# First steps of two Mamba scans and of a mixture of experts: small preparations moved between engines, first weights split in parts

**Profile.** How to read it: one execution, slowest core, us unless ns; L and a number is a source line. 1 busy time by engine, 2 the same in 40 slices (tenths; PEclk the granted TensorE clock), 3 DMA queues, 4 the chain that set the end, 5 groups by cost and what they waited for, 6 DMA issues and landing times. The chain is left out here.

```text
span 3915.8 us, 68396 instructions
## 1 busy us (share of the span) xinstructions
PE 3604.8 (92%) x20846; PEld 2970.9 (76%) x20848; DVE 2434.0 (62%) x4784; ACT 1883.1 (48%) x3420; POOL 2224.8 (57%) x1638
## 2 busy tenths in 40 slices
PE   8699979999999999999684999999979889999998
PEld 8466668888888888888453777777779767777776
DVE  6488844344443444443586777777755567777776
ACT  1478733333333333333345666666633465555554
POOL 2588837666666766665313555555558745554554
PEclk9899989999999999999656999999999989999999
DMA  9133332222222222221471111111146511111111
GB/s 313 50 97 110 100 94 53 51 45 52 55 54 43 54 50 43 64 32 26 124 238 53 56 54 56 60 55 59 40 151 210 160 45 55 54 55 59 56 49 38
DMA packets 299344, 304.92 MB, mean 78 GB/s; under 512 B 108584, under 2 KB 250090, under 8 KB 298980
## 3 DMA queue, kind: packets, MB, share of 16 engines
q1 hardware_dynamic: 177684, 244.16, 20.3%
q0 software_dynamic: 119808, 54.68, 7.6%
q10 hardware_dynamic: 1616, 3.15, 0.3%
HBM read 163.33 MB, written 137.89 MB: 77 GB/s over the span
## 5 line engine op out<-in xcount | busy, mean ns | idle before, releaser
L1203 POOL TENSOR_TENSOR m_ht_lo<-m_act,m_ht_hi 128x492 fp32r<-128x492 f32 x320 | 431.8, 1349 | 319.9 <-DVE m_ht_hi L1143 319.9
L1149 DVE SCALAR_TENSOR_TENSOR m_prod<-m_pH,m_cols,m_gate 128x492 f32<-128x492 f32 x320 | 233.5, 730 | 532.7 <-ACT m_gate L1252 416.2
L1218 POOL DMA_INDIRECT dram_res<-mf_decay_all,m_to_row x160 | 385.6, 2410 | 133.9 <-issue 82.4
L1252 ACT ACTIVATE m_gate<-m_pG,m_gate_bias 128x492 f32<-128x492 f32 x320 | 215.0, 672 | 484.2 <-PE m_pG L1323 480.7
L1342 PE MATMUL m_pO<-m_w_hi,m_ht_hi 128*123 128x256 f32 x1280 | 361.7, 283 | 1.5 <-issue 1.3
L1342 PE MATMUL m_pO<-m_w_lo,m_ht_hi 128*123 128x256 f32 x1280 | 359.4, 281 | 0.0
L1342 PE MATMUL m_pO<-m_w_hi,m_ht_lo 128*123 128x256 f32 x1280 | 359.0, 280 | 0.0
L2026 POOL TENSOR_TENSOR mb_seg_hi<-mb_da_hi,mb_upto 128x1024 fp32r<-128x1024 f32 x64 | 121.0, 1890 | 344.5 <-DVE mb_yz L2155 335.4
L2026 POOL TENSOR_TENSOR mf_seg_hi<-mf_da_hi,mf_upto 128x1024 fp32r<-128x1024 f32 x64 | 121.0, 1890 | 327.3 <-DVE mf_yz L2155 320.6
L1323 PE MATMUL m_pH<-m_xt_hi,m_w_hi 128*128 128x492 f32 x640 | 249.2, 389 | 6.7 <-issue 6.7
L1323 PE MATMUL m_pG<-m_xt_hi,m_w_hi 128*128 128x492 f32 x640 | 248.9, 389 | 0.0
(11 more groups left out here) (485 smaller groups left out, 11037.5 us busy)
## 6 DMA issues: line engine op xcount, KB each, us to landing
m_raw<-in_w_experts SPq DMA_DIRECT2D x32, 768.0 KB, 5.2
dram_buf<-mf_decay_all SPq DMA_DIRECT2D x41, 487.5 KB, 9.4
m_x_in<-dram_buf SPq DMA_DIRECT2D x40, 455.0 KB
dram_xt<-c_xt SPq DMA_DIRECT2D x32, 512.0 KB, 3.1
mf_xt<-dram_xt SPq DMA_DIRECT2D x64, 256.0 KB
mb_xt<-dram_xt SPq DMA_DIRECT2D x64, 256.0 KB, 2.6
dram_buf<-mf_decay_all SPq DMA_DIRECT2D x32, 320.0 KB
n_x_in<-in_x SPq DMA_DIRECT2D x16, 512.0 KB, 8.2
```

The lines of the kernel that those rows point to most:

```text
L1149: v.scalar_tensor_tensor(out=prod[hc % 2][:], in0=pH[hc % 2][:], scalar=cols[:, 0, bass.ds(e, 1), hc:hc + 1].rearrange("p o c -> p (o c)") ...
L1203: p.tensor_tensor(ht[1][:, hc, :], act_f[hc % 2][:], ht[0][:, hc, :].bitcast(F32), ALU.subtract).then_inc(h_low.sem, 1)
L1218: pool.indirect_dma_start(res0[:, :], bass.IndirectOffsetOnAxis(ap=to_row[0:GP, it.lane % HELD, t:t + 1], axis=0), scaled_out[it.s][0:GP, ...
L1252: a.activation(gate[hc % 2][:], pG[hc % 2][:], ACT.Identity, bias=gate_bias[u][:, hc:hc + 1]).then_inc(gated.sem, 1)
```

**Timings so far.**

| | before |
|---|---|
| time, median of 3 (lowest to highest) | 3922.25 us (3922.17 to 3926.52) |
| the profiled execution: time, span | 3917.47 us, 3915.8 us |
| busy share of the span: TensorE, VectorE, ScalarE, GpSimd | 92%, 62%, 48%, 57% |
| mean granted TensorE clock | 0.954 |
| first instruction of the forward scan | 2086.03 us |
| first loads of the experts | 2875.84 us |
| first instruction of the backward scan | 3112.81 us |

**Reference program.**

```python
def _mamba2(x, in_w, conv_w, conv_b, dt_bias, A_log, Dp, norm_w, out_w):
    zxbcdt = x @ in_w.T
    z = zxbcdt[..., :D_INNER]
    xBC = zxbcdt[..., D_INNER:D_INNER + CONV_DIM]
    dt = jax.nn.softplus(zxbcdt[..., D_INNER + CONV_DIM:] + dt_bias)
    xBC = jax.nn.silu(_dconv(xBC, conv_w, conv_b))
    xh = xBC[..., :D_INNER].reshape(Bsz, L, NHEADS, HEADDIM)
    Bm = xBC[..., D_INNER:D_INNER + D_STATE]
    Cm = xBC[..., D_INNER + D_STATE:]
    A = -jnp.exp(A_log)
    # scan over tokens: S = S * exp(dt A) + (dt x) B ; y = S C
    y = _ssd(dt, A, xh, Bm, Cm) + Dp[None, None, :, None] * xh
    y = y.reshape(Bsz, L, D_INNER) * jax.nn.silu(z)
    y = y * jax.lax.rsqrt(jnp.mean(y * y, -1, keepdims=True) + EPS) * norm_w
    return y @ out_w.T
...
# experts of the second layer, C = 320 rows of each of the 32 experts
g = jnp.einsum('ech,ehf->ecf', buf, w_gate)
u = jnp.einsum('ech,ehf->ecf', buf, w_up)
y = jnp.einsum('ecf,efh->ech', jax.nn.silu(g) * u, w_down)
```

**Modification.** In each scan: ScalarE writes the fades of the whole straight into `whole2`, by four exponentials of 64 x 128 from PSUM in place of one of 128 x 512, and VectorE's four copies go; the sum against `past` comes first of the three. `skip_c` is filled in ScalarE's first part, and `skip_d` is made by one GpSimd multiplication in place of four of ScalarE. `ow_n` is made by one GpSimd multiplication in place of four of ScalarE; its rounding on ScalarE and its low part on GpSimd come one step later. Of `u`, GpSimd zeroes only the columns that the first halo copy reads, and it zeroes `state` between the first and the second part of the weights. In the experts, the first expert's three weights are loaded, cast and split one after the other, and TensorE waits for each where it needs it.

```diff
@@ -1642,6 +1642,15 @@
         up = Steps(sem("up"), 2); silu = Steps(sem("silu"), 2); mul = Steps(sem("mul"), 2)
         h_high = Steps(sem("h_high"), 2); h_low = Steps(sem("h_low"), 2)
         down = Steps(sem("down"), 2); kept = Steps(sem("kept"), 2)
+        first_loaded, first_high, first_low = [sem(f"first_loaded{n}") for n in range(3)], sem("first_high"), sem("first_low")
+
+        def first(it):
+            return isinstance(it.g, int) and it.g == 0
+
+        def loaded(it):
+
+            return it.turn * 16 + (16 if it.lane else 0)
+
         with nc.Block() as block:
             @block.sync
             def _(sp):
@@ -1649,6 +1658,11 @@
                     e = it.g if isinstance(it.g, int) else sp.snap(it.g)
                     sp.wait_ge(w_low.sem, w_low.at(it.g - 4))
                     Carrier.carry(sp)
+                    if first(it):
+
+                        for n in range(3):
+                            sp.dma_start(raw[0][:, n], weights[0, n].rearrange("(k p) f -> p k f", p=P)).then_inc(first_loaded[n], 16)
+                        return
                     sp.dma_start(raw[it.lane][:], weights[bass.ds(e, 1)].rearrange("o w (k p) f -> p (o w) k f", p=P)).then_inc(w_loaded[it.lane], 16)
 
                 def load_rows(it):
@@ -1678,7 +1692,14 @@
                 v = nc.vector
 
                 def weights_high(it):
-                    dve.wait_ge(w_loaded[it.lane], it.turn * 16 + 16)
+                    if first(it):
+                        for n in range(3):
+                            dve.wait_ge(first_loaded[n], 16)
+                            v.tensor_copy(w[0][0][:, n], raw[0][:, n]).then_inc(first_high, 1)
+                        dve.wait_ge(first_high, 3)
+                        dve.sem_inc(w_high.sem, 1)
+                        return
+                    dve.wait_ge(w_loaded[it.lane], loaded(it))
                     dve.wait_ge(down.sem, down.at(it.g - 4))
                     v.tensor_copy(w[0][it.lane][:], raw[it.lane][:]).then_inc(w_high.sem, 1)
 
@@ -1709,6 +1730,13 @@
                 p = nc.gpsimd
 
                 def split(it):
+                    if first(it):
+                        for n in range(3):
+                            pool.wait_ge(first_high, n + 1)
+                            p.tensor_tensor(w[1][0][:, n], raw[0][:, n], w[0][0][:, n].bitcast(F32), ALU.subtract).then_inc(first_low, 1)
+                        pool.wait_ge(first_low, 3)
+                        pool.sem_inc(w_low.sem, 1)
+                        return
                     pool.wait_ge(w_high.sem, w_high.at(it.g))
                     p.tensor_tensor(w[1][it.lane][:], raw[it.lane][:], w[0][it.lane][:].bitcast(F32), ALU.subtract).then_inc(w_low.sem, 1)
 
@@ -1763,11 +1791,14 @@
                         i.then_inc(turned.sem, 1)
 
                 def up_products(it):
-                    pe.wait_ge(w_low.sem, w_low.at(it.g))
+                    if not first(it):
+                        pe.wait_ge(w_low.sem, w_low.at(it.g))
                     pe.wait_ge(x_low.sem, x_low.at(it.g))
                     for f in range(KD):
                         pe.wait_ge(mul.sem, mul.at(it.g - 1, f + 1))
                         for n_w, bank in ((0, pG), (1, pU)):
+                            if first(it) and f == 0:
+                                pe.wait_ge(first_low, n_w + 1)
                             n = 0
                             for k in range(KD):
                                 for i, j in PARTS:
@@ -1777,6 +1808,8 @@
                         last.then_inc(up.sem, 1)
 
                 def down_products(it):
+                    if first(it):
+                        pe.wait_ge(first_low, 3)
                     pe.wait_ge(h_low.sem, h_low.at(it.g))
                     for s_, (at, m) in enumerate(SUBS):
                         if s_ == 0:
@@ -1870,7 +1903,7 @@
         pY = bank[7][:]
 
         made, prep, dt_pe, dt_act, dt_done = sem("made"), sem("prep"), sem("dt_pe"), sem("dt_act"), sem("dt_done")
-        w_high, w_low, own_act, skips, ow_high, ow_low = sem("w_high"), sem("w_low"), sem("own_act"), sem("skips"), sem("ow_high"), sem("ow_low")
+        w_high, w_low, own_act, skips, ow_high, ow_low, ow_scaled = sem("w_high"), sem("w_low"), sem("own_act"), sem("skips"), sem("ow_high"), sem("ow_low"), sem("ow_scaled")
         x_loaded = [sem(f"x_loaded{i}") for i in range(2)]; r_loaded = [sem(f"r_loaded{i}") for i in range(2)]
         stored = [sem(f"stored{i}") for i in range(2)]
         chunk = Steps(sem("chunk"), CX)
@@ -2027,6 +2060,17 @@
                                             upto[:].unsqueeze(1).to_broadcast([P, NH, P]), ALU.mult)
                     i.then_inc(seg_p.sem, 1)
 
+                def skips_made(it):
+                    if first(it):
+                        pool.wait_ge(own_act, 4 + 2 * CC)
+                        p.tensor_tensor(skip_d[:], env.ident[:].unsqueeze(1).to_broadcast([P, CC, P]),
+                                        skip_c[:].unsqueeze(2).to_broadcast([P, CC, P]), ALU.mult).then_inc(skips, 1)
+
+                def scale_out(it):
+                    if first(it):
+                        pool.wait_ge(loads.out_in, 32)
+                        p.tensor_tensor(ow_n[:], ow_raw, norm_c[:].unsqueeze(2).to_broadcast([P, CC, D]), ALU.mult).then_inc(ow_scaled, 1)
+
                 def split_out(it):
                     if first(it):
                         pool.wait_ge(ow_high, 1)
@@ -2036,7 +2080,7 @@
                     if it.b % 2 == 0:
                         pair = it.b // 2
                         if first(it):
-                            pool.wait_ge(dt_done, 1 + BATCH)
+                            pool.wait_ge(dt_act, 3)
                             Carrier.carry(pool)
                         pool.wait_ge(renewed.sem, renewed.at(it.q - 2))
                         Carrier.carry(pool)
@@ -2088,15 +2132,17 @@
                                 pattern=[[d, P]], channel_multiplier=-d).then_inc(made, 1)
                 p.affine_select(out=past[:], in_=past[:], compare_op=ALU.is_gt, fill=0.0, base=0,
                                 pattern=[[-d, P]], channel_multiplier=d).then_inc(made, 1)
-                p.memset(state[:], 0.0).then_inc(made, 1)
-                p.memset(u[:], 0.0).then_inc(made, 1)
-                pool.wait_ge(made, 7)
+
+                p.memset(u[:, :, :, 0:HALO] if backward else u[:, :, :, P:W], 0.0).then_inc(made, 1)
                 for n, c in enumerate(COLUMNS):
+                    if n == 1:
+                        p.memset(state[:], 0.0).then_inc(made, 1)
                     pool.wait_ge(w_high, n + 1)
                     p.tensor_tensor(w[1][:, :, c], w_raw[:, :, c], w[0][:, :, c].bitcast(F32), ALU.subtract).then_inc(w_low, 1)
+                pool.wait_ge(made, 7)
                 for stage in (seg_p, st_pool, ms_pool, indexed):
                     stage.open(pool)
-                pipelined(pool, DEPTH, NT, 8, (11, fade_state), (12, root), *experts, (8, segments), (10, split_out))
+                pipelined(pool, DEPTH, NT, 8, (11, fade_state), (12, root), *experts, (8, segments), (8, skips_made), (9, scale_out), (11, split_out))
 
             @block.vector
             def _(dve):
@@ -2202,14 +2248,12 @@
                     if first(it):
                         dve.wait_ge(dt_act, 3)
                         v.tensor_tensor(dt_fade[:], dt[:], fade[:], ALU.mult).then_inc(dt_done, 1)
-                        for b in range(BATCH):
-                            v.tensor_copy(whole2[side(b), b // 2], whole[side(b), b * TB:(b + 1) * TB, :]).then_inc(dt_done, 1)
-                        dve.wait_ge(dt_done, 1 + BATCH)
+                        dve.wait_ge(dt_done, 1)
 
                 def steps_of_tokens(it):
 
                     if first(it):
-                        dve.wait_ge(own_act, 4)
+                        dve.wait_ge(own_act, 4 + 2 * CC)
                         done(v.tensor_tensor(dt[:], dt[:], fade[:], ALU.mult))
                         done(v.tensor_tensor(dt[:], whole[:], dt[:], ALU.subtract))
                         done(v.tensor_tensor(dt[:], dt[:], t1[:], ALU.add))
@@ -2228,7 +2272,7 @@
                 assert n[0] == AFTER_GROW
                 done(v.tensor_scalar(dt[:], grow[:], -1.0, None, ALU.add))
                 done(v.tensor_tensor(dt[:], dt[:], t2[:], ALU.subtract))
-                dve.wait_ge(made, 7)
+                dve.wait_ge(made, 6)
                 dve.wait_ge(loads.conv_in, 16)
 
                 experts = [(12, add_expert)] if pick else []
@@ -2320,25 +2364,16 @@
                 def spreads(it):
                     if first(it):
                         act.wait_ge(dt_pe, 1)
-                        for place, to in zip(DT_BANKS, (grow, fade, whole)):
+                        for place, to in zip(DT_BANKS, (fade, grow)):
```

(33 more changed lines are left out.)

**Outcome.** The edit hardly moved the run time (-0.28%).

| | before | after |
|---|---|---|
| time, median (lowest to highest) | 3922.17 us (3911.81 to 3926.52) | 3908.67 us (3904.63 to 3910.17) |
| ratio after to before, 95% interval | | 0.9972 (0.9960 to 0.9984), about 11 us less |
| profiled execution: time, span | 3917.47, 3915.8 us | 3910.17, 3908.5 us |

The account below looks back on a forecast made before the run. Bound: latency of a chain through all engines while a pipeline is empty. Terms 5.9 + 0.7 + 1.4 + 1.3 + 0.4 + 2.0 = 11.7 us, about 11 kept, gave 3911.5 us, range 3904 to 3918.

Parts of the forecast that it names:

- The copies into the doubled fade: Start of each scan: VectorE's four copies into whole2 delay the next convolution; removing them gains 5.9 us first, 0.7 us second scan.
- The second term: Second scan: taking the four copies into whole2, which take 0.97 us there, off VectorE gains 0.7 us.
- The skips on ScalarE: Skip scaling moved to GpSimd: about 1.4 us in the second scan; about 1.3 us in the first from TensorE running faster.
- The terms 1.4 + 1.3: Skips: 1.4 us in the second scan from moving ScalarE's scaling, 1.3 us in the first from TensorE no longer running slowly.
- Output weights: Scaling taken off ScalarE: TensorE was busy until just before needing ScalarE, so 0.2 us each, 0.4 us.
- Fewer zeros: GpSimd's zeroing at scan start: the first product waits for its tokens' DMA, not for GpSimd, so no gain.
- Experts: First expert's weights in three parts: product waits for the tokens' low part; 2.4 us less 0.4 us for two DMA issues.
- The strongest way to end slower: Unprofiled copies take 1 us; output weights' split on GpSimd holds root and send some 2 us per scan: 3926 us; slower 0.03.
- one for one: Pipeline start of each scan: later tiles inherit its start, so microseconds saved there reach the end in full.
- the forecast's 9.7: Gain forecast for the scans: copies 5.9 + 0.7, skips 1.4 + 1.3, output weights 0.4 us.

**Why the prediction held in its sum and not in its terms.**

The forecast was 3911.5 us and 11 us of gain, in the range 3904 to 3918. Measured were 3908.67 us and a ratio of 0.9972 (0.9960 to 0.9984), 11 us. The main cause is that VectorE and ScalarE are rid of work on the chain that fills each scan's pipeline, in which chunks of channels are projected, convolved and made into the first tile's inputs. Without VectorE's four copies the third chunk's convolution follows the second's sooner by 5.65 us in the forward and 1.3 us in the backward scan, and without the making of the skips on ScalarE the fourth follows the third sooner by 3.0 us in each. Against this stands a first convolution that starts 1.0 and 0.5 us later. The fourth convolution comes 7.6 and 3.8 us sooner, the first tile's inputs 8.0 and 4.7 us. The kernel before with the copies and the skips alone changed took 0.9982 (0.9971 to 0.9992) of its time, 7 us less, and had its fourth convolution where the whole change has it, within 0.05 us in both scans.

1. *The copies into the doubled fade hold VectorE 7.11 us in the first scan and 0.97 us in the second, so taking them away gives 5.9 and 0.7 us.* Right in kind and nearly in size: from the second chunk's convolution to the third's it is 5.65 and 1.3 us less. The second term was low because there the wait had fallen on the multiplication ahead of the copies (2.45 us where it takes 0.69 alone), which the change also spares in part. With the copies put back into the changed kernel they took 4.28 and 4.27 us, and the third convolution came 3.8 us later in both scans. A copy between GpSimd's multiplications takes 0.22 us; the rest is waiting for them. In the backward scan of the kernel before, the four copies fell between two of them.

2. *The skips on ScalarE cost 1.4 us in the second scan, as TensorE's chunk is ready by then, and only TensorE's speed (1.3 us) in the first.* This step failed, as it named the wrong product: the convolution that waited needed a chunk that TensorE had finished before the skips began (its matmuls start at 3138.59, the skips at 3143.66), and the product taken for it, at 3143.8, was the next chunk's. So the whole of ScalarE's 3.0 us was on the path, in both scans. With the skips put back into the changed kernel, third to fourth convolution took 7.36 us in place of 4.38 in both. The terms 1.4 + 1.3 stood for 3.0 + 3.0.

3. *Output weights 0.2 us in each scan.* Small, as forecast, but not measured apart: with the scaling still on ScalarE, and copies and skips changed, the first tile's inputs in the forward scan started at 40.37 us against 40.35, in the backward scan at 41.67 against 41.17. How much of the 0.5 us is TensorE's clock stays open.

4. *Fewer zeros give nothing, since the first product waits for the tokens' DMA.* The term was right for this change, the reason only half so. In the backward scan of the kernel before it was VectorE, slowed by GpSimd's late subtractions, that set the first convolution (12.25 us; 4.27 us behind its first product, as elsewhere, would be 11.65). With the change and the eight small copies of the next point out of the way, this convolution started at 12.26 us with all the zeros and at 10.47 without, 0.5 us of it by the load.

5. *A cost that the prediction left out.* The change puts the eight small copies of the skips' columns into ScalarE's first part, ahead of the signals that open its stages. TensorE's first product then waits for those signals, 1.0 and 1.1 us longer than before, and the first convolution starts 1.0 and 0.5 us later. With the copies moved into idle time of ScalarE, the first product was again released by the DMA, and the kernel took 3905.34 us, 0.9955 (0.9939 to 0.9972) of the time before. The interval overlaps that of the change; the fourth convolution shows 0.25 and 2.2 us of gain.

6. *Experts: the first product will wait for the tokens' low part; 2.4 us less 0.4 us for DMA issues.* The wait was right: that part ended at 2882.81 and the product started at 2882.86 us, 2.8 us sooner after the first load than before. But 1.5 us are left at the backward scan's start in the profiled execution, and 1.3 us in the mean of eight traces. What takes the rest is the clock: TensorE comes up to 2.4 GHz at 14.5 us after the first load in both kernels, so the sooner start only runs more matmuls at 1.2 GHz (22 of 24 in place of 12). Over the eight traces, the first product starts at 8.3 to 9.5 us with three parts and at 10.7 to 11.1 us with one, and the fast matmuls at 14.5 to 15.0 and 14.5 to 15.8 us.

7. *The strongest way to end slower: outside the profiler the copies take only 1 us, and the split of the output weights holds the root on GpSimd by 2 us in each scan.* It does hold it: the root of the first tile in the forward scan is ahead of the kernel before by 5.7 us, where VectorE's part of the tile is ahead by 8.0. But the output addition needs it only later, and nothing waited. Whether the copies are as long in executions without the profiler isn't seen directly; the timed gain of 11 us fits with their full length.

The sum came out because the misses cancel. On the first tile the scans gained 8.0 + 4.7 = 12.7 us in place of the forecast's 9.7. But microseconds saved at a scan's start did not reach its end one for one, as the forecast had assumed. Each scan gave back 1.6 us by the fourth tile, because in the changed kernel a stretch of that work fell to half clock (matmuls of 0.63 us in place of 0.40): in the forward scan the kernel before ran it at full clock (1.00 against 0.68), in the backward scan it had a shorter slow stretch there (0.88 against 0.79). At the ends of the scans a further slow stretch cost the changed kernel 1.3 us of its lead in the forward scan, and one of the kernel before gave it 1.6 us in the backward scan. That leaves 5.0 + 4.6 us, with the experts' 1.5 us 11.1 us. That these stretches nearly cancel the larger gain is luck.

The SBUF page of the Trainium skill, "SBUF — State Buffer", in its section "SBUF: two separate sides", says that VectorE and GpSimd share one pair of ports as an exclusive lock, held for a whole instruction, and its section "Who interferes with whom" counts copies among the operations that can take it. The traces agree: a copy of 64 x 128 takes 0.22 us between GpSimd's multiplications and 1.91 or 4.66 us beside them, and it ends within 0.1 us of the end of one of them. The one of 4.66 us starts, by its row, while GpSimd issues an indirect DMA and 0.8 us ahead of the first of the two multiplications that it lasts through; what held it from there the rows don't show.

What stays open: what decides in which stretch TensorE's clock falls. Two forward scans that were alike to 0.03 us at the first tile's inputs stood 5.0 us apart at the 32nd tile, one having run stretches of 3.5 and 7 us at 0.51 of the clock and the other the same stretches at 1.00. And the 3.8 us by which the profiled execution of the change was slower ahead of the first scan lie in unchanged code; traces of the other kernels start their first scan between 2084.7 and 2088.5 us.

**What to carry to other kernels.**

While a pipeline fills, every engine's once-only work is on the path, so move it to where that engine idles, and look for what now stands ahead of the signals that let other engines start. To tell which of two engines releases an operation, find the very instruction that makes its operand, by its turn in the list, and not the nearest one of the same line. A start that comes sooner can be worth less than it seems where TensorE comes out of idleness: here 2.8 us left 1.5, as the clock came back at the same moment.

**What the runs showed of the hardware.**

- A VectorE copy of 64 x 128 float32 between SBUF tiles takes 0.22 us between GpSimd's multiplications; beside them it took 1.9 us, and once 4.66 us, through two of them in a row.
- Signals from ScalarE's queue ran ahead of its work: those that follow eight small copies in its program reached TensorE 0.7 us before the last copy ended (first product at 7.23 us, copies until 7.93).
- A stretch at 1.2 GHz in the first tiles cost the changed kernel 1.6 us of its lead in each scan, and two such stretches of 3.5 and 7 us cost another kernel 3.6 us by the first output and 5.0 us by the 32nd tile. Two kernels of 3912.65 and 3908.67 us had spans of 3921.1 and 3908.5 us when profiled.
